# Layers 1 to 3 of two batch tiles merged into one pass of 256-column matmuls in a recommendation tower

## The diff under test

Layers 1 to 3 of tiles 0 and 1 are done once, with 256 columns in each matmul, at the place of the old layers 1; tiles 2 and 3 keep theirs. `pairs` and `h1_cols` are twice as wide, and `h2_cols` lies in a buffer of ids that is free by then. The three transposes of tile 0's pairs stand in the middle of gram 1, those of tile 1 in the merged layers. Layer 3 of the merged unit stands in the middle of gram 2. One group of tile 2 moves from before the old layers 1 to between layers 1 and 2 of the unit.

```diff
@@ -70,10 +70,13 @@
     AT[0, g_] = i_
 for g_, i_ in enumerate([7, 8, 9, "mid0", "gram1"]):
     AT[1, g_] = i_
-for g_, i_ in enumerate(["layers0", "layers0", "layers1", "gram2", "gram2"]):
+for g_, i_ in enumerate(["layers0", "layers0", "within0", "gram2", "gram2"]):
     AT[2, g_] = i_
 for g_, i_ in enumerate(["layers2", "gram3", "gram3", "gram3", "gram3"]):
     AT[3, g_] = i_
+UNIT_OF = [0, 0, 1, 2]
+UNITS = 3
 SEQUENCE = [(t, g) for t in range(TILES) for g in range(NG)]
 assert len(AT) == len(SEQUENCE)
...
@@ -148,9 +151,10 @@
         cols = sb("cols", [DIM, TILES, FEATS, ROWS])
         inter = sb("inter", [ROWS, WRAPPED * 32])
         packed = sb("packed", [ROWS, PAIRS])
-        pairs = sb("pairs", [CHUNK + 1, CHUNKS, ROWS])
-        h1_cols = sb("h1_cols", [128, K1, ROWS])
-        h2_cols = sb("h2_cols", [128, K2, ROWS])
+        pairs = sb("pairs", [CHUNK + 1, CHUNKS, 2 * ROWS])
+        h1_cols = sb("h1_cols", [128, K1, 2 * ROWS])
+        h2_cols = ids_wide[0][:, :].bitcast(fp32).rearrange("p (m n) -> p m n", m=K2)
         y = sb("y", [1, BATCH])
...
@@ -186,6 +190,8 @@
         def h1_at(t, n):
+            if t < 2:
+                return ps_h1[n // 2][:, 2 * (n % 2):2 * (n % 2) + 2, :]
             if t < LAST:
                 return ps_h1[n // 2][:, n % 2, :]
             return ps_h1[n][:, 0, :] if n < 2 else ps_gram[(t + 1) % 2][:, n - 2, 0:ROWS]
...
@@ -198,13 +204,18 @@
         def h2_at(t, m):
+            if t < 2:
+                return ps_gram[1][:, 1 - m, 0:2 * ROWS]
             return ps_gram[t % 2][:, 1 - m, 0:ROWS]
-        def y_at(t):
-            return [ps_gram[1][0:1, 1, ROWS:2 * ROWS], ps_gram[0][0:1, 1, ROWS:2 * ROWS], ps_cols[0][0:1, 0, :],
-                    ps_gram[1][0:1, 1, ROWS:2 * ROWS]][t]
+        def samples(t):
+            return slice(0, 2 * ROWS if t < 2 else ROWS)
+        def y_at(u):
+            return [ps_gram[1][0:1, 1, 2 * ROWS:4 * ROWS], ps_cols[0][0:1, 0, :], ps_gram[1][0:1, 1, ROWS:2 * ROWS]][u]
         ids_loaded = sem("ids_loaded")
         ids_wide_loaded = [sem(f"ids_wide_loaded{i}") for i in range(NALL)]
...
@@ -263,7 +274,7 @@
             return s // 2
-        H1_BEFORE = [2 * t for t in range(TILES)]
+        H1_BEFORE = [2 * UNIT_OF[t] for t in range(TILES)]
         PAIRS_BEFORE = list(range(TILES))
...
@@ -387,9 +398,13 @@
                 pe.wait_ge(cols_by_act, (done + 1) // 2)
                 pe.wait_ge(cols_by_dve, done // 2)
                 pe.wait_ge(lookup_copied, NL if t < LATE_FROM else NALL)
-                if t >= 2:
-                    pe.wait_ge(h2_ready, K2 * (t - 1))
+                if t == 2:
+                    pe.wait_ge(pairs_ready, 1)
+                elif t == 3:
+                    pe.wait_ge(h2_ready, K2)
+                    pe.wait_ge(y_ready, 1)
                 for q in range(Q):
                     if q == HALF:
                         between()
...
@@ -405,46 +420,48 @@
                 return nc.tensor.transpose(pairs_at(t, c), packed[:, CHUNK * c:CHUNK * (c + 1)], identity[:, :])
             def layer1_dense(t, n, start):
-                nc.tensor.matmul(h1_at(t, n), w_dense_sum[:, 128 * n:128 * (n + 1)], cols[:, t, DENSE, :],
+                nc.tensor.matmul(h1_at(t, n), w_dense_sum[:, 128 * n:128 * (n + 1)], cols[:, 0:2, DENSE, :] if t < 2 else cols[:, t, DENSE, :],
                                  start=start, stop=False, skip_group_check=True)
             def layer1(t, c, n):
                 k = CHUNK + (c == CHUNKS - 1)
-                return nc.tensor.matmul(h1_at(t, n), w_pairs_sb[0:k, c, 128 * n:128 * (n + 1)], pairs[0:k, c, :],
+                return nc.tensor.matmul(h1_at(t, n), w_pairs_sb[0:k, c, 128 * n:128 * (n + 1)], pairs[0:k, c, samples(t)],
                                         start=False, stop=c == CHUNKS - 1, skip_group_check=True)
             def layer2(t, n, m):
-                return nc.tensor.matmul(h2_at(t, m), w2_sb[:, n, 128 * m:128 * (m + 1)], h1_cols[:, n, :],
+                return nc.tensor.matmul(h2_at(t, m), w2_sb[:, n, 128 * m:128 * (m + 1)],
+                                        h1_cols[:, n, samples(t)],
                                         start=n == 0, stop=n == K1 - 1)
             def layer3(t):
                 for m in range(K2):
-                    pe.wait_ge(h2_ready, K2 * t + m + 1)
-                    last = nc.tensor.matmul(y_at(t), w3_sb[:, m:m + 1], h2_cols[:, m, :],
+                    pe.wait_ge(h2_ready, K2 * UNIT_OF[t] + m + 1)
+                    last = nc.tensor.matmul(y_at(UNIT_OF[t]), w3_sb[:, m:m + 1], h2_cols[:, m, samples(t)],
                                             start=m == 0, stop=m == K2 - 1)
                 last.then_inc(y_summed, 1)
-            def layers(t, between):
-                for n in range(K1):
-                    layer1_dense(t, n, start=n % 2 == 0)
+            def transpose_all_pairs(t):
                 pe.wait_ge(inter_ready, len(TRANSPOSED) * (t + 1))
                 pe.wait_ge(packed_ready, CHUNKS * (t + 1))
                 for c in range(CHUNKS):
                     last = transpose_pairs(t, c)
                 last.then_inc(pairs_transposed, 1)
-                between()
+            def layers(t, within):
+                for n in range(K1):
+                    layer1_dense(t, n, start=n % 2 == 0)
+                transpose_all_pairs(t)
                 pe.wait_ge(pairs_ready, t + 1)
                 for half in range(2):
                     for c in range(CHUNKS):
                         for n in range(2 * half, 2 * half + 2):
                             last = layer1(t, c, n)
                     last.then_inc(h1_summed, 1)
+                within()
                 for n in range(K1):
                     if n % 2 == 0:
                         pe.wait_ge(h1_ready, H1_BEFORE[t] + n // 2 + 1)
-                    if n == 0 and t > 0:
-                        pe.wait_ge(y_ready, t)
                     for m in range(K2):
                         last = layer2(t, n, m)
                         if n == K1 - 1:
...
@@ -455,7 +472,7 @@
                 for n in range(K1):
                     layer1_dense(t, n, start=True)
                 pe.wait_ge(packed_ready, CHUNKS * t + 1)
-                pe.wait_ge(y_ready, LAST)
+                pe.wait_ge(y_ready, UNITS - 1)
                 transpose_pairs(t, 0).then_inc(pairs_transposed, 1)
                 pe.wait_ge(inter_ready, len(TRANSPOSED) * (t + 1))
                 for c in range(1, CHUNKS):
...
@@ -492,18 +509,16 @@
                 transposes_at(f"late{i - NL}")
                 look_up(i)
             transposes_at("gram1")
-            gram(1, lambda: None)
+            gram(1, lambda: transpose_all_pairs(0))
             transposes_at("layers0")
             pe.wait_ge(w_dense_ready, 1)
             pe.wait_ge(lookup_copied, NALL)
-            layers(0, lambda: None)
-            transposes_at("layers1")
-            layers(1, lambda: layer3(0))
+            layers(1, lambda: transposes_at("within0"))
             transposes_at("gram2")
-            gram(2, lambda: None)
+            gram(2, lambda: layer3(1))
             transposes_at("layers2")
-            layers(2, lambda: layer3(1))
+            layers(2, lambda: None)
             transposes_at("gram3")
             gram(3, lambda: layer3(2))
             layers_last(3)
...
@@ -576,35 +591,39 @@
             def copy_pairs(t):
                 act.wait_ge(pairs_transposed, t + 1)
                 nc.scalar.activation(
-                    pairs[0:CHUNK, :, :],
+                    pairs[0:CHUNK, :, ROWS:2 * ROWS] if t == 1 else pairs[0:CHUNK, :, 0:ROWS],
                     ps_gram[t % 2][0:CHUNK, 0, 0:CHUNKS * ROWS].rearrange("p (c n) -> p c n", n=ROWS),
                     ACT.Copy).then_inc(pairs_ready, 1)
             def layer1(t):
-                if t > 0:
-                    act.wait_ge(h2_summed, K2 * t)
+                if UNIT_OF[t] > 0:
+                    act.wait_ge(h2_summed, K2 * UNIT_OF[t])
                 for half in range(2):
                     act.wait_ge(h1_summed, H1_BEFORE[t] + half + 1)
-                    nc.scalar.activation(h1_cols[:, 2 * half:2 * half + 2, :], ps_h1[half][:, 0:2, :],
+                    n_cols = samples(t).stop
+                    nc.scalar.activation(h1_cols[:, 2 * half:2 * half + 2, samples(t)],
+                                         ps_h1[half].rearrange("p a n -> p (a n)")[:, 0:2 * n_cols]
+                                         .rearrange("p (a n) -> p a n", a=2),
                                          ACT.Relu).then_inc(h1_ready, 1)
             def layer2(t):
-                if t > 0:
-                    act.wait_ge(y_summed, t)
+                u = UNIT_OF[t]
+                if u > 0:
+                    act.wait_ge(y_summed, u)
                 for m in range(K2):
-                    act.wait_ge(h2_summed, K2 * t + m + 1)
```

(37 more changed lines are left out.)

## What the kernel has to compute

```python
e = stack([tbl_n[ids[:, n]] for n in range(26)], axis=1)         # 512 x 26 x 128, fp32
combined = concatenate([dense[:, None, :], e], axis=1)           # 512 x 27 x 128
inter = einsum('bfd,bgd->bfg', combined, combined)               # 27 x 27 per sample
flat = inter[:, iu, ju]                                          # the 351 pairs above the diagonal
h = concatenate([dense, flat, dense], axis=1)                    # 512 x 607
h = maximum(h @ W_top1 + b_top1, 0)                              # 512 x 512
h = maximum(h @ W_top2 + b_top2, 0)                              # 512 x 256
y = h @ W_top3                                                   # 512 x 1
```

## The kernel as it stood

| what | value |
|---|---|
| median of three runs | 122.6 us (122.5 to 123.01) |
| the profiled execution: its time, its span | 123.64 us, 121.8 us |
| TensorE matmuls busy | 110.8 us, 91% of the span |
| VectorE, ScalarE, GpSimd busy | 66.2, 64.3, 77.5 us |
| gram 1 on TensorE | 65.22 to 71.65 us |
| layers 0 and 1 with the groups among them | 71.65 to 87.44 us |
| gram 2 on TensorE | 87.44 to 93.9 us |
| share of TensorE in the chain that ended last | 67% |
| granted TensorE clock | full in every slice |

### One profiled run, no edit

How to read it: one execution, slowest core, us unless ns; L and a number is a source line. 1 busy time by engine, 2 the same in 40 slices (tenths; PEclk the granted TensorE clock), 3 DMA queues, 4 the chain that set the end, 5 groups by cost and what they waited for, 6 DMA issues and landing times.

```text
span 121.8 us, 3532 instructions
## 1 busy us (share of the span) xinstructions
PE 110.8 (91%) x1505; PEld 93.7 (77%) x1505; DVE 66.2 (54%) x116; ACT 64.3 (53%) x102; POOL 77.5 (64%) x72
## 2 busy tenths in 40 slices
PE   6999979879799999998998998999799698899793
PEld 2366758758588887887997997989699498799690
DVE  5497996979989999902907976000201501234200
ACT  3599897998699998431082055252200513720522
POOL 3787787878887889868977877786878730000000
PEclk9999999999999999999999999999999999999999
DMA  2799999999999999962111212121211210000000
GB/s 76 246 225 239 233 237 231 232 236 221 248 223 228 235 249 241 175 187 67 30 43 43 54 32 59 43 65 48 65 46 34 61 43 0 5 5 1 5 0 0
DMA packets 7349, 14.35 MB, mean 118 GB/s; under 512 B 2026, under 2 KB 3302, under 8 KB 7334
## 3 DMA queue, kind: packets, MB, share of 16 engines
q1 hardware_dynamic: 5130, 9.80, 34.2%
q0 software_dynamic: 2048, 4.20, 15.0%
q10 hardware_dynamic: 156, 0.13, 0.3%
HBM read 14.12 MB, written 0.00 MB: 116 GB/s over the span
## 4 chain that ended last, share of the span: by engine, by line
PE 67%; DMA 9%; ACT 8%; SPq 6%; DVE 5%; issue 4%; ACTq 0%; DVEq 0%
PE ps_gram L399 21%; PE ps_gram L362 11%; PE ps_gram L364 11%; DMA table<-in_tbl 9%; PE ps_h L413 8%; PE ps_gram L417 6%; PE ps_cols L377 4%; SPq L275 3%; DVE inter L707 3%; DVE table_low L696 2%; ACT cols L519 2%; SPq L276 2%; PE ps_h L408 1%; ACT pairs L578 1%; PE ps_gram L405 1%
## 5 line engine op out<-in xcount | busy, mean ns | idle before, releaser
L333 POOL DMA_INDIRECT rows<-in_tbl,ids_rows x64 | 76.6, 1197 | 20.3 <-issue 19.2
L362 PE MATMUL ps_gram<-one_hot,table_high 125*128 125x512 f32 x90 | 36.9, 411 | 2.8 <-DVE table_low L696 1.5
L364 PE MATMUL ps_gram<-one_hot,table_low 125*128 125x512 f32 x90 | 35.8, 397 | 0.0
L688 DVE TENSOR_SCALAR one_hot<-ids_wide,row_of 125x512 fp32r<-125x512 int32 x68 | 28.1, 478 | 0.0
L399 PE MATMUL ps_gram<-cols 128*27 128x27 f32 x1024 | 26.3, 291 | 2.0 <-ACT cols L519 1.2
L399 PEld LDWEIGHTS ps_gram<-cols 128*27 128x27 f32 x1024 | 25.7, 213 | 2.9 <-ACT cols L519 2.2
L362 PEld LDWEIGHTS ps_gram<-one_hot,table_high 125*128 125x128 f32 x90 | 17.4, 193 | 8.3 <-issue 3.9
L364 PEld LDWEIGHTS ps_gram<-one_hot,table_low 125*128 125x128 f32 x90 | 17.3, 193 | 3.5
L667 DVE COPY cols<-ps_cols 128x512 f32<-128x512 f32 (+1 forms) x10 | 7.3, 728 | 20.2 <-PE ps_cols L377 20.2
L707 DVE STREAM_TRANSPOSE inter<-ps_gram 128x704 f32<-128x704 f32 (+2 forms) x12 | 11.9, 1109 | 9.2 <-PE ps_gram L399 8.4
L696 DVE TENSOR_TENSOR table_low<-table,table_high 125x1280 fp32r<-125x1280 f32 (+3 forms) x13 | 14.0, 1079 | 3.2 <-ACT table_high L565 2.3
(11 more groups left out here) (48 smaller groups left out, 63.6 us busy)
## 6 DMA issues: line engine op xcount, KB each, us to landing
table<-in_tbl SPq DMA_DIRECT2D x5, 560.0 KB
ids_wide<-in_ids_lookup SPq DMA_DIRECT2D x8, 256.0 KB, 8.7
table<-in_tbl SPq DMA_DIRECT2D x3, 448.0 KB
rows<-in_tbl,ids_rows POOLq DMA_INDIRECT x64, 7.4
w_pairs_sb<-in_w_pairs SPq DMA_DIRECT2D x1, 702.0 KB
table<-in_tbl SPq DMA_DIRECT2D x3, 224.0 KB
w_dense<-in_w_dense SPq DMA_DIRECT2D x1, 512.0 KB
w_sb<-in_w SPq DMA_DIRECT2D x1, 512.0 KB
```

What stands on the lines that cost most here:

```text
L333: nc.gpsimd.indirect_dma_start(out=rows[:, n, t, :], out_offset=None, in_=tables[GATHERED[n]][:, :], in_offset=bass.IndirectOffsetOnAxis(a ...
L362: nc.tensor.matmul(lookup_at(i), table_high[i % HBUF][:, c, :], hot, start=c == 0, stop=False)
L364: nc.tensor.matmul(lookup_at(i), table_low[i % LOWBUF][:, c, :], hot, start=False, stop=c == COUNTS[i] - 1).then_inc(one_hot_used, 1)
L688: nc.vector.tensor_scalar(one_hot[:, (BEFORE[i] + n) % SLOTS, 0:n_cols], ids, row_of[c][:, n:n + 1], None, ALU.is_equal).then_inc(one_hot_ ...
```

## On the chip

Slower: a run takes 1.3% more time than it did.

With the change the kernel took 125.26 us (median of ten runs, 124.12 to 127.71), the kernel before 123.13 us in the ten runs beside them: a ratio of 1.013, with a 95% interval of 1.008 to 1.018, so 1.0 to 2.2 us slower. Forecast were 124.5 us, that is +1.9 us on a base of 122.6, and a range of 123.2 to 125.4: the measured median lies at its upper end, 0.5 us of that because the kernel before took 123.13 us in these runs.

The account below looks back on a forecast made before the run. TensorE was taken to bound the stretch from 65 us on. Merging -1.3, wait +2.0, pairs' transposes +0.3 and layer 3 +0.9 gave +1.9 us on 122.6, so 124.5 us, range 123.2 to 125.4.

Parts of the forecast that it names:

- The price of the wait: Middle of gram 1: TensorE waits about 2.0 us for VectorE's three transposes of tile 0 and ScalarE's packing.
- the packing: Middle of gram 1: ScalarE's packing follows VectorE's transposes and takes 0.70 us of TensorE's wait.
- the rest of the first, longest transpose: Middle of gram 1, at 68.4 us: about 0.5 us of VectorE's first transpose of tile 0 remains.
- the two others: Middle of gram 1: VectorE's other two transposes of tile 0 take 0.7 us of the wait.
- the three transposes of the pairs: TensorE's transposes of tile 0's pairs, now in the middle of gram 1, add 0.34 us.
- The reason of the crawl: Beside gram 1: VectorE's transposes are slow because a read of PSUM crawls beside the gram's small matmuls; 6.95 us for three.
- What the merging saves: Layers of tiles 0 and 1: one 6.5 us copy goes, 48 wider instructions grow by 5.2 us; saves about 1.3 us.
- Layer 3 in gram 2: Merged layer 3 moves from a costless wait into gram 2: four instructions of 0.22 us, 0.9 us on the path.

Follow-up runs that it names:

- a second trace: The changed kernel with the merged unit's layer 3 moved out of gram 2 into layers 2, gram 1 left as changed; 1.011 of before (1.006 to 1.015).

## Review

### Why the prediction was right, and where its reasons were not

**The main cause.** The change makes TensorE wait in the middle of gram 1, where it had never waited: the transposes of tile 0's pairs need VectorE's 32 x 32 transposes and ScalarE's packing to be done there, and both engines crawl beside the gram. With the change gram 1 took 8.94 us for 6.43, 1.73 us of it this wait. The run that shows it kept the whole change and only put 2 us of spare matmuls ahead of gram 1, so that VectorE was done first: the wait was gone, and from the start of gram 1 to the end the kernel took 56.6 us, as before the change, against 59.0 us with it. The opposite run, the kernel before with nothing but these transposes moved into gram 1 and the layers not merged, took 58.1 us for the 56.6 of before. These are single traces; the timed ratios of the two runs, 1.018 (1.000 to 1.035) and 1.008 (0.998 to 1.018) of before, are too wide to add to them.

**The price of the wait: right, a little high.** 2.0 us were forecast, 1.73 us were measured, and 1.50 us in a second trace. The prediction had the right pieces: when the gram pauses, what is left of VectorE's work runs fast, and then comes the packing. It put 0.5 us on the rest of the first, longest transpose and 0.7 us on the two others. Of the first, which took 3.68 us, only about 0.14 us was left when the half gram was over at 67.44 us; the two others took the 0.7 us, the packing 0.69, and TensorE began 0.14 us behind it. Two smaller costs were too low: the three transposes of the pairs took 0.56 us for the 0.34 us allowed, as they did in the kernel before where they followed a wait (0.57 us at 96.43), and the gram's two halves took 0.22 us more than the unbroken gram, for which nothing was allowed.

**The reason of the crawl: wrong.** The prediction said that a read of PSUM crawls beside small matmuls. The trace before already spoke against it: VectorE's sum of the dense weights, SBUF to SBUF, took 2.27 us beside gram 0. In the run with spare matmuls ahead of gram 1 ScalarE's packing, also SBUF to SBUF, took 2.45 us beside the gram for 0.70. With only the step of the gram's reads from SBUF changed from 512 to 4 bytes, and its writes to PSUM as they were, the sum took 0.68 us and the three transposes 1.63 us for 4.40. (That run computes other values than the gram's; shapes, counts and waits are the same.) It is TensorE's stepped reads of SBUF that hold the other engines up. The wait didn't depend on which reason is right, since the forecast took the slow transposes from their row and not from the reason. The Trainium skill, "SBUF — State Buffer", section "Door 1: The DMA port swizzle", says that each access which crosses to a new 16-byte line pays a penalty; the traces agree, with 26 ns for a record of the gram at steps of 512 bytes and 13 to 16 ns at 4 bytes. The Trainium skill, in the same "SBUF — State Buffer", section "Who interferes with whom", says that "PE and ACT never wait on anyone" and that only the port pair of VectorE and GpSimd causes contention; here the measurement decides, since ScalarE's packing took 3.5 times as long beside the gram.

**What the merging saves: right.** 1.3 us were forecast for one copy of the layers less and wider matmuls in the other. The stage won 0.99 us, and 1.5 us if the clock's 0.53 us are taken out; in the two runs with spare matmuls and a full clock it won 1.4 us. The 16 matmuls of layer 2 took 3.46 us with 256 columns and 1.79 us with 128, 0.216 us each for the estimated 0.22. The Trainium skill, "TensorE: Matmul & The Clock Gate", section "Back-to-back issue gap", lists 134 cycles for 128 columns and 262 for 256, a ratio of 1.96; the trace agrees in the ratio, with 1.93. Its records of fp32 are longer than those cycles would be at 2.4 GHz: 134 cycles are 56 ns, an estimate from this page of the Trainium skill, and the record took 112 ns.

**Layer 3 in gram 2: right, a little high.** 0.9 us were forecast, and gram 2 took 0.77 us more. Put back into the wait for the copy of the pairs it made gram 2 0.6 us shorter and the time between the pairs' transposes and layer 1 0.3 us longer: with 256 columns it no longer fits into that wait for nothing, so its new place cost 0.3 to 0.5 us more than the old one would have.

**What the prediction missed.** Behind the wait the granted clock fell to 1.2 GHz for 3.4 us, and eight transposes took 1.55 us for 1.02: +0.53 us. With spare matmuls in the wait they took 1.04 us at 2.4 GHz, and the mean clock was below full in one of four executions, for 12 of 14 with the change. That the idle wait brings the clock down is thus suggested and not shown: it was below full in two of four executions of the kernel with spare matmuls ahead of gram 1, which has no wait, and in two of four with layer 3 moved back, which has it. And every merged kernel takes more time outside its span (2.14 to 2.26 us over the span, for 1.76 to 1.95 us in the kernel before and 1.80 to 1.95 us in a kernel where only the transposes were moved); the cause stays open.

**The sum.** The terms give +2.51 - 0.99 + 0.77 + 0.14 = +2.43 us in the traces, and the timed runs +1.0 to +2.2 us, around the forecast +1.9 us. The forecast was close in part by luck: the wait (0.27 us too high), layer 3 (0.13) and the merging (0.2 us too little won) stand against the clock that was missed (0.53), the split gram (0.22) the pairs' transposes (0.22 too low) and 0.14 us behind gram 2.

### What to carry to other kernels

Work moved to another place in TensorE's order is free only if what it needs is ready there, and how long a helper takes must be read from rows of that very place: the same three transposes took 1.64 us or 6.95 us, by what TensorE did beside them. When an operation is many times slower beside another engine's work, look for a slow operation of another kind there too; one SBUF-to-SBUF row would have shown that PSUM was not to blame. And where TensorE reads columns with a large step, look at the layout of that operand: with 4-byte steps the stretch from gram 1 on took 54.2 us for 59.0, more than the order of the work around the gram moved here. Whether a layout that keeps the gram's values can have that step without other costs, no run shows.

### What the runs showed of the hardware that was not expected

- With operands in 4-byte steps instead of 512-byte steps, 128 gram records took 1.66 us for 3.35 us, 13 ns each for 26 (in gram 0, at the full clock), and neither VectorE nor ScalarE was slowed beside them. Beside the stepped reads VectorE's 704-element transpose took 5.77 us for 0.92, and ScalarE's 512-column copy 3.1 to 3.2 us for 0.60.
- The page "TensorE: Matmul & The Clock Gate" of the Trainium skill, section "Back-to-back issue gap", gives about 25 ns as the issue floor for up to 64 columns. The gram before kept to 25 ns, which looked like that floor; the 13 ns of the run with 4-byte steps show that it was not. The measurement decides here, for matmuls that go to four column tiles of the array in turn, as `tile_position` in the gram has them.
- The gram with 512-byte steps took 3.37 us for half a tile at a granted clock of mostly 1.2 GHz and 3.35 us at 2.4 GHz, while transposes and matmuls with 128 columns took about 1.5 times as long in stretches that lay in good part at the lower one (1.55 us for 1.02, and 4.57 us for 2.94).
- With the faster gram TensorE stood idle for 1 to 2.4 us within the gram, and no engine is named for it. What it waited for stays open.
